# The last group's function on DVE instead of Pool, the question for the general path asked earlier, the wait for the last store moved

## The diff under test

The last iteration of DVE, ACT and Pool is taken out of the loop over groups. For the last group DVE makes the linear line itself from `Z` (`tensor_scalar`), adds the first hinge, takes the four steps, and makes the three closing operations; Pool has nothing of the last group. PE and ACT have an order of their own for it. Of the small block (the "question"), the six operations of L1734 to L1739 stand in `capacity_kept`, ahead of the first chunk, the two of L1741 and L1742 in `capacity_flag`, behind it, and the matmul in PE's order. The wait for the last store goes from the end of the first block to the sync engine's branch of the general block.

```diff
@@ gpsimd: the loop
                         if g >= 3:
                             close(m0 - 1)
+                        if g > NG:
+                            break
                         pair(m0)
...
-                close(NG * NC - 1)
@@ sync, first block
-                sp.wait_ge(out_stored, NG * 16 + 16)
@@ sync, general block
+                sp.wait_ge(out_stored, NG * 16 + 16)
                 with if_open(sp):
@@ tensor
                 pe.wait_ge(z_ready, NG * G4)
-                out_matmuls(m0 - 2, NC - 2, NG - 2)
                 function(m0, 0, 1)
                 function(m0, 0, 0)
+                pe.wait_ge(cand_used, units)
+                pe.wait_ge(o_steps, 6)
+                pe.matmul(PS[0][0:1, 0:P], S[2][:, 0:1], ident[:, :], start=True, stop=True).then_inc(o_sum, 1)
+                out_matmuls(m0 - 2, NC - 2, NG - 2)
                 out_matmuls(m0 - 1, NC - 1, NG - 2)
+                function(m0 + 1, 1, 1)
+                function(m0 + 1, 1, 0)
                 for c in range(NC):
-                    if c + 1 < NC:
-                        function(m0 + c + 1, c + 1, 1)
-                        function(m0 + c + 1, c + 1, 0)
+                    if c + 2 < NC:
+                        function(m0 + c + 2, c + 2, 1)
+                        function(m0 + c + 2, c + 2, 0)
                     out_matmuls(m0 + c, c, NG - 1)
@@ scalar
-                for g in range(NG + 2):
+                for g in range(NG + 1):
                     iteration(g)
+                m0 = (NG - 1) * NC
+                act.wait_ge(z_ready, NG * G4)
+                lines_of(m0, 0, 1, ENTRIES)
+                gate(m0, 0)
+                gelu_and_half(m0, 0)
+                for c in range(1, NC):
+                    gate(m0 + c, c)
+                    gelu_and_half(m0 + c, c)
+                    lines_of(m0 + c, c, 1, ENTRIES)
@@ vector
+                def capacity_kept():
...
+                    dve.drain()
+                    dve.wait_ge(bm_read, (NG - 1) * FILLS + F_ROWS + 1)
...
+                def capacity_flag(link):
+                    dve.wait_ge(o_sum, 1)
...
+                def last_function(c):
+                    m0 = (NG - 1) * NC
+                    m, lines_before = m0 + c, m0 * ENTRIES + c * (ENTRIES - 1)
+                    a, e, s = acc[m % 2], gelu[m % 2], gates[m % 2]
+                    hinge = ring[m % 2 * ENTRIES + 1:(m % 2 + 1) * ENTRIES]
+                    dve.wait_ge(z_ready, NG * G4)
+                    dve.wait_ge(merged, m - 1)
+                    dve.tensor_scalar(a, Z[c], A0[:, c:c + 1], K0[:, c:c + 1], ALU.mult, ALU.add).then_inc(linear_made, 1)
+                    dve.wait_ge(linear_made, c + 1)
+                    dve.wait_ge(lined, lines_before + 1)
+                    dve.tensor_tensor(a, a, hinge[0], ALU.add).then_inc(paired, 1)
+                    for n in range(STEPS):
...
+                        dve.scalar_tensor_tensor(a, hinge[n + 1], HS[:, n + 1, c:c + 1], a, ALU.mult, ALU.add).then_inc(stepped, 1)
+                    if c == 0:
+                        finish(NG - 2)
...
+                    dve.wait_ge(gelu_ready, m + 1)
+                    dve.tensor_tensor(a, a, e, ALU.subtract).then_inc(differed, 1)
...
+                    dve.wait_ge(gate_ready, m + 1)
+                    dve.tensor_tensor(a, a, s, ALU.mult).then_inc(gated, 1)
...
+                    dve.wait_ge(out_summed, m - 1)
+                    dve.tensor_tensor(G[m % 2], a, e, ALU.add).then_inc(merged, 1)
...
-                for g in range(NG + 2):
+                for g in range(NG + 1):
                     iteration(g)
+                link = capacity_kept()
+                for c in range(NC):
+                    last_function(c)
+                    if c == 0:
+                        capacity_flag(link)
                 finish(NG - 1)
-        with nc.Block() as block:
-            o_steps, o_sum = sem("o_steps"), sem("o_sum")
...
@@ vector, general block
                 with if_open(dve):
+                    dve.wait_ge(out_stored, NG * 16 + 16)
```

More of the change, by code:

```diff
@@ L1131, in build @@
         gelu = [carve(GW) for _ in range(2)]
-        gate = [carve(GW) for _ in range(2)]
+        gates = [carve(GW) for _ in range(2)]
         acc = [carve(GW) for _ in range(2)]
@@ L1179, in build @@
         xna_ready, y_made = sem("xna_ready"), sem("y_made")
+        o_steps, o_sum, linear_made = sem("o_steps"), sem("o_sum"), sem("linear_made")
         ENTRIES, STEPS = HINGES + 1, HINGES - 1
@@ L1240, in close @@
                 def close(m):
-                    a, e, s = acc[m % 2], gelu[m % 2], gate[m % 2]
+                    a, e, s = acc[m % 2], gelu[m % 2], gates[m % 2]
                     pool.wait_ge(stepped, m * STEPS + STEPS)
@@ L1464, in normalised, with lines_of, gate, gelu_and_half @@
                     last.then_inc(xna_ready, 1)
+                def lines_of(m, c, i0, i1):
+                    for i in range(i0, i1):
+                        dst = ring[m % 2 * ENTRIES + i]
+                        if i < 2:
+                            wait(act, paired, m - 1)
+                        else:
+                            wait(act, stepped, (m - 2) * STEPS + i - 1)
+                        if i == 0:
+                            last = act.activation(dst, Z[c], ACT.Identity, bias=K0[:, c:c + 1], scale=A0[:, c:c + 1])
+                        else:
+                            last = act.activation(dst, Z[c], ACT.Relu, bias=HO[:, i - 1, c:c + 1], scale=HW[:, i - 1, c:c + 1])
+                        last.then_inc(lined, 1)
+                def gate(m, c):
+                    act.wait_ge(fn_summed[1], m + 1)
+                    wait(act, gated, m - 1)
+                    act.activation(gates[m % 2], BFN[1][:, :], ACT.Tanh, bias=bgh[:, c:c + 1], scale=0.5).then_inc(tanh_ready, 1)
+                def gelu_and_half(m, c):
+                    act.wait_ge(fn_summed[0], m + 1)
+                    wait(act, merged, m - 1)
+                    act.activation(gelu[m % 2], BFN[0][:, :], ACT.Gelu, bias=PT[:, bc_at + c:bc_at + c + 1]).then_inc(gelu_ready, 1)
+                    act.wait_ge(tanh_ready, m + 1)
+                    act.activation(gates[m % 2], gates[m % 2], ACT.Identity, bias=half[:, 0:1], scale=0.5).then_inc(gate_ready, 1)
                 def iteration(g):
@@ L1469, in lines @@
                     def lines(c, i0, i1):
[L1471 to L1484, removed]
-                    def gate_of(c):
[L1487 to L1492, removed]
-                    def gelu_of(c):
[L1495 to L1502, removed]
+                        if g >= 2:
+                            lines_of(m0 + c, c, i0, i1)
+                    def gate_of(c):
+                        if g >= 2:
+                            gate(m0 + c, c)
+                    def gelu_of(c):
+                        if g >= 2:
+                            gelu_and_half(m0 + c, c)
                     slots = 1 <= g <= NG
@@ L1710, in iteration @@
                         step(g, 3, 3)
+                def capacity_kept():
+                    link = Chain(dve, o_steps)
+                    left = resto.rearrange("p (g k) -> p g k", k=8)[:, :, 0]
+                    bounds = taken.rearrange("p (g k) -> p g k", k=2)
+                    dve.drain()
+                    dve.wait_ge(bm_read, (NG - 1) * FILLS + F_ROWS + 1)
+                    link(dve.tensor_tensor(OPEN[:, :], left, bounds[:, :, 1], ALU.is_gt))
+                    link(dve.tensor_tensor(OPEN[:, :], OPEN[:, :], bounds[:, :, 0], ALU.mult))
+                    link(dve.tensor_scalar(S[0], PMALL[:, :], float(P), None, ALU.is_gt))
+                    link(dve.tensor_reduce(S[1][:, 0:1], S[0], AX.X, ALU.max))
+                    link(dve.tensor_reduce(S[1][:, 1:2], OPEN[:, :], AX.X, ALU.max))
+                    link(dve.scalar_tensor_tensor(S[2][:, 0:1], S[1][:, 0:1], over[:, :], S[1][:, 1:2], ALU.max, ALU.max))
+                    return link
@@ new lines, in capacity_flag @@
+                def capacity_flag(link):
+                    dve.wait_ge(o_sum, 1)
+                    link(dve.tensor_reduce(S[3][0:1, 0:1], PS[0][0:1, 0:P], AX.X, ALU.max))
+                    link(dve.tensor_scalar(flag2[0:1, 0:1], S[3][0:1, 0:1], 0.0, None, ALU.is_gt))
+                def last_function(c):
+                    m0 = (NG - 1) * NC
+                    m, lines_before = m0 + c, m0 * ENTRIES + c * (ENTRIES - 1)
+                    a, e, s = acc[m % 2], gelu[m % 2], gates[m % 2]
+                    hinge = ring[m % 2 * ENTRIES + 1:(m % 2 + 1) * ENTRIES]
[6 more added lines that the diff above has]
+                    for n in range(STEPS):
+                        dve.wait_ge(lined, lines_before + n + 2)
+                        if n == 0:
+                            dve.wait_ge(paired, m + 1)
+                        else:
+                            dve.wait_ge(stepped, m * STEPS + n)
```

(25 more changed lines are left out.)

## The program it belongs to

```python
t = jnp.max(xx[:, None, :] + Wt[None, :, :], axis=-1) + bt
z = t[:, :, None]
cvx = jnp.max(z * sl_cvx[None] + of_cvx[None], axis=-1)
ccv = jnp.min(z * sl_ccv[None] + of_ccv[None], axis=-1)
trop = s * cvx + (1.0 - s) * ccv
classical = jax.nn.gelu(xf @ Wc + bc, approximate=False)
g = jax.nn.sigmoid(xf @ Wg + bg)
fused = g * trop + (1.0 - g) * classical
out = fused @ Wd + bd
```

## The kernel as it stood

| what | us |
|---|---|
| median of 3 runs (lowest, highest) | 1678.17 (1677.93, 1678.49) |
| profiled execution: its own time | 1678.43 |
| profiled execution: span of the trace | 1676.7 |
| PE busy | 1418.2 |
| DVE busy | 1302.1 |
| ACT busy | 968.7 |
| Pool busy | 407.8 |

### Its profile

The page is one execution under the profiler, slowest core; times in us unless marked ns, Lnnn a source line. Parts: engine busy times, 40 slices in busy tenths (PEclk is TensorE's granted clock), DMA queues, the critical chain, the costliest instruction groups (busy, mean ns, idle before and its releaser), DMA issues. The chain is left out here.

```text
span 1676.7 us, 21945 instructions
## 1 busy us (share of the span) xinstructions
PE 1418.2 (85%) x6987; PEld 794.3 (47%) x7073; DVE 1302.1 (78%) x2941; ACT 968.7 (58%) x1460; POOL 407.8 (24%) x325
## 2 busy tenths in 40 slices
PE   1984999999997967978988988888888888889874
PEld 1763566666664733434444444444444444444442
DVE  7788554454453779889999999999998999999865
ACT  4741333323334634477678678677677687687675
POOL 4000000000000110034334333333333333333455
PEclk9995999999997979999999999999999999999986
DMA  4410000000000000000000000000000000000000
GB/s 123 108 52 1 1 1 1 1 1 1 1 1 1 1 1 1 1 1 7 1 7 7 1 7 7 1 7 6 3 7 1 7 7 1 7 7 1 7 7 14
DMA packets 27440, 17.39 MB, mean 10 GB/s; under 512 B 3242, under 2 KB 25018, under 8 KB 27322
## 3 DMA queue, kind: packets, MB, share of 16 engines
q1 hardware_dynamic: 25210, 11.75, 2.5%
q10 hardware_dynamic: 2112, 4.19, 0.9%
HBM read 11.74 MB, written 4.19 MB: 10 GB/s over the span
## 5 line engine op out<-in xcount | busy, mean ns | idle before, releaser
L1299 PE MATMUL ps<-WP,work 128*128 128x512 bf16 x2218 | 564.3, 383 | 85.3 <-ACT work L1442 23.5
L1299 PEld LDWEIGHTS ps<-WP,work 128*128 128x128 bf16 x2304 | 206.8, 98 | 377.9 <-DVE work L1622 70.9
L833 ACT ACTIVATE work<-ps,c,sc 128x512 f32<-128x512 f32 x128 | 99.5, 778 | 243.7 <-PE ps L792 242.4
L855 DVE SCALAR_TENSOR_TENSOR work<-ps,nc,WB 128x512 f32<-128x512 f32 x128 | 95.9, 751 | 157.9 <-PE ps L797 157.2
L1622 DVE SCALAR_TENSOR_TENSOR work<-ps,work 128x512 f32<-128x512 f32 x240 | 178.5, 744 | 19.5 <-ACT work L1454 6.2
L1622 DVE SCALAR_TENSOR_TENSOR EX<-ps,work,EX 128x512 f32<-128x512 f32 x224 | 167.1, 746 | 28.4 <-PE ps L1299 13.8
L1622 DVE SCALAR_TENSOR_TENSOR M<-ps,work,M 128x512 f32<-128x512 f32 x224 | 167.0, 746 | 21.6 <-PE ps L1299 11.4
L1245 POOL TENSOR_TENSOR work<-work 128x512 f32<-128x512 f32 x64 | 83.0, 1297 | 377.4 <-DVE work L1635 377.4
L1440 ACT ACTIVATE work<-ps,work 128x1024 bf16<-128x1024 bf16 x96 | 106.8, 1113 | 99.0 <-PE ps L1279 99.0
L804 PEld LDWEIGHTS ps<-Wo,work 128*128 128x128 f32 x1024 | 133.0, 191 | 59.0 <-issue 50.9
L1238 POOL TENSOR_TENSOR work<-EX 128x512 f32<-128x512 f32 x64 | 82.8, 1294 | 259.8 <-ACT EX L1483 259.5
(11 more groups left out here) (298 smaller groups left out, 2227.4 us busy)
## 6 DMA issues: line engine op xcount, KB each, us to landing
work<-in_adj_dram SPq DMA_DIRECT2D x16, 256.0 KB, 3.0
out_dram<-work SPq DMA_DIRECT2D x16, 256.0 KB, 2.3
W<-in_L_ffn_W_dram SPq DMA_DIRECT2D x2, 512.0 KB
Wo<-in_L_ffn_Wo_dram SPq DMA_DIRECT2D x1, 512.0 KB
WtS<-in_L_ffn_Wt_dram SPq DMA_DIRECT2D x1, 256.0 KB
Wc<-in_L_ffn_Wc_dram SPq DMA_DIRECT2D x1, 256.0 KB
Wg<-in_L_ffn_Wg_dram SPq DMA_DIRECT2D x1, 256.0 KB
Wd<-in_L_ffn_Wd_dram SPq DMA_DIRECT2D x1, 256.0 KB
```

The lines of the kernel that those rows point to most:

```text
L833: act.activation(h1[e % 2], PS[1 + e % 2][:, :], ACT.Relu, bias=c1[:, e:e + 1], scale=sc1[:, e:e + 1]).then_inc(h1_ready, 1)
L855: dve.scalar_tensor_tensor(h2[e % 2].rearrange("p (t n) -> p t n", n=P), PS[3 + e % 2][:, :].rearrange("p (t n) -> p t n", n=P), nc2[:, e: ...
L1299: last = pe.matmul(PS[u % CB4][:, :], OHT[q % 2][:, k * P:(k + 1) * P], WP[:, part, :], start=(part == 0), stop=(part == 2))
```

## On the chip

The edit hardly moved the run time (-0.42%).

The changed kernel takes 1671.51 us (median of 6 runs, 1670.49 to 1673.07) against 1678.35 us before: a ratio of 0.9958, 95% interval 0.9946 to 0.9969, about 7 us less. The profiled execution took 1672.13 us, with a span of 1670.3 us. The last copy into Z, which opens the last group's function, ends 0.28 us earlier than before, so nearly the whole difference arises behind it.

A forecast was written before the change was run, and what follows sets the result against it. DVE's chain was to bound the last group's function, 29.8 us against 32.6 (2.8 us won); with 2.8 us more at the kernel's end, 5.6 us together, giving 1672.5 us, between 1669.3 and 1675.3.

The forecast's parts named there:

- 2.8 us to the function of the last group: Last group's function, with DVE the chain's one engine: 29.8 us against 32.6, so about 2.8 us won.
- 2.8 us to the end of the kernel: Kernel's end: the question's 2.6 us vanish and a little of the blocks' ends lies under the store, 2.8 us won.
- the store stays in series: Kernel's end: sync engine reads the flag only after the store (2.8 us with the block's end), so little is hidden.
- the last 4.1 us of the kernel: From the question's end to the end of the span: these 4.1 us were to stay nearly whole.
- a chunk on DVE at 6.9 us: Last group: four steps 3.32 us, four tensor_tensor about 0.69 us each, the linear line and small gaps; 27.6 us for four chunks.
- an estimate of 0.65: Linear line on DVE: 0.65 us for 512 columns, estimated from a row of 0.34 us for 128.
- perhaps 0.5 us for this wait: In DVE's chain: perhaps 0.5 us waiting for the previous group's matmuls, before its sum with X (0.7 us).
- the question's first six operations: Start of the last group on DVE: they fall where DVE would wait for Z anyway.
- The feared way to the other side: Chunks 1 to 3: ACT's late gate and gelu idle DVE 2 to 3 us each, time about 1680 us; slower: 0.06.
- The reason that I gave: Last group: ACT should keep ahead, since its hinges for a chunk take less than DVE's steps (3.32 us).

## Looking back

### Why the prediction was right, and where two terms of it were off

The forecast was 1672.5 us and the kernel took 1671.51, 7 us less than before. The direction and the size came out, but of two terms one was too large and one too small for the profiled execution, and they partly cancelled: I gave 2.8 us to the function of the last group (here from the last copy into Z to the end of the last sum with X) and 2.8 us to the end of the kernel; the two traces show 1.53 and 4.59 us. That the sum came so close is in part luck.

**The main cause.** Most of the gain, 4.59 of the 6.4 us between the two spans, lies in the tail behind the last sum with X. Before, three things stood there one behind the other: the store with its block's end (2.8 us), the question (2.5 us) and the general block (4.1 us). Now only the general block is left, and the store lies under it. Moving the question forward and moving the wait for the store are both needed for that: with the wait put back the tail was 6.45 us instead of 4.80, with the question put back 7.63, with both put back 9.62, against 9.39 before the change.

**The step that failed: that the store stays in series, with only "a little of the blocks' ends" under it, "for the sync engine reads the flag only after the store".** The forecast left nearly all of the store's 2.8 us ahead of the last 4.1 us of the kernel, a tail of 6.6 us where 4.80 was measured. Those 4.1 us did stay nearly whole (from DVE's read of the flag to the end of the span 3.6 us before, 4.0 us now), but DVE's read now comes 0.8 us after the last sum and not after the store. I took the sync engine for the last to arrive. It was not: it drained at 1668.3 us, DVE at 1670.0. DVE and ACT read the flag and branch past the whole general path, and reach the closing drain 3.0 and 2.7 us after their branches; with the wait moved they set out while the store is in flight, so the store lies under their jump and not in front of it. With the wait for the store alone put back the tail was 1.65 us longer. With the general path's instructions left out, the two were through in 0.1 to 0.2 us, the tail fell from 4.80 to 3.00 us, and only then did the store set the end.

**What the jump waits for.** Between the branches of ACT and DVE (1666.9 and 1667.0 us) and their drains, three packets of instructions moved in the changed kernel, two on one queue and one on another: the first began at 1667.77 and the last ended at 1669.29 us, shortly ahead of the drains at 1669.6 and 1670.0. (The view below has a fourth, which began at 1670.19, behind the drains.) The five other traces with the general path in place, that of the kernel before among them, show the same three in the same place; with the path left out there was none. "Runtime: NRT & Kernel Launch" in the Trainium skill, section "Instruction fetch mechanics", says that a taken branch to a target outside the instructions already fetched has to wait for a DMA fetch. The traces agree: the jumps of 2.7 to 3.0 us and the instruction packets come and go together. One thing is left open: PE skips its part of the path too, and was at its drain 0.4 us after its branch; why it was not held up no run shows. The DMA view of the changed kernel, 1664 to 1670.3 us (queue, kind: packets, MB, share):

```profile
q1 hardware_dynamic: 528, 0.26, 14.3%
q14 instruction: 3, 0.02, 1.4%
q8 instruction: 1, 0.02, 1.1%
```

and with the general path left out, 1664 to 1669 us:

```profile
q1 hardware_dynamic: 528, 0.26, 17.7%
```

**Right: a chunk on DVE at 6.9 us.** It took 6.85 us: four steps in 3.32 us, four tensor_tensor at 0.69 us each and the linear line at 0.54 us, against an estimate of 0.65. That a cost taken from rows of the same form carries over so well is the reason why the direction was safe. The new function alone, with the kernel's end as before, ran at a ratio of 0.9982 (0.9973 to 0.9991), about 3 us less.

**Mis-sized in the profiled execution: the first chunk.** Of the 2.8 us forecast for the function the profiled execution kept 1.53. DVE stood 1.00 us for the previous group's output products, which took 2.82 us while PE's granted clock averaged 0.65 of full speed. In four other kernels with the same function, whose clock there was 0.83 to 1.00, DVE did not wait and the function took 32.6 to 32.8 us, 2.6 to 2.8 us less than the 35.39 us of before, whose clock in that stretch was 0.92. In the one other trace with a low clock (0.68, the new function with the kernel's end as before) DVE waited 0.96 us and the function took 33.60 us. So the forecast fits the executions with a quick clock. Its sum had perhaps 0.5 us for this wait; the wait was 1.00 and 0.96 us with a slow clock and nothing with a quick one. No run set the clock; that it makes the wait is read from the output products, 2.82 us long in the slow trace and 2.05 us in a quick one with the same order of PE. With PE's old order put back the clock was full throughout this stretch, and DVE came to the second chunk 9.29 us after the last copy into Z, against 9.28 us with the new order at a clock of 0.90; whether the new order exposes the function more to a slow clock stays open.

Also, the forecast put the question's first six operations where DVE would wait for Z anyway. They ended at 1633.03 us, 1.4 us behind the last copy into Z, because two of them grew beside Pool. That cost little: with the question put back behind the function, the function took 32.59 us, against 32.77 us with the wait for the store put back and the question ahead.

**The feared way to the other side did not come.** ACT's gate and gelu ahead of the hinges of chunks 1 to 3 were to make DVE idle 2 to 3 us a chunk. The first hinge of chunk 1 came just in time (ACT ended it at 1642.48, DVE began to add it at 1642.59), and chunks 2 and 3 had no wait. It was close in chunk 1: where the question was put back behind the function, DVE waited there for ACT, 0.36 us with the store's wait moved and 0.62 us with it as before. The reason that I gave was also not right: ACT's hinges for a chunk do not take less than DVE's steps, but 3.63 us against 3.32. ACT kept up because its whole chunk, gate and gelu included, took about 5.3 us (from 1645.21 to 1650.48, gate to gate) against DVE's 6.85.

### What to carry to other kernels

Look at the end of a kernel by arrivals: list when each engine reaches the closing drain, and shorten the way of the last one only. A wait for a last store belongs behind everything that other engines can do meanwhile, a jump over unused code above all. A gain that crosses PE's slow clock should be reckoned at either level, for the function here came out 1.1 us apart between two traces of the same work (33.86 and 32.77 us).

### What the runs showed of the hardware that I had not expected

- Leaving a branch behind was not free for DVE and ACT with the general path to skip: 2.9 us on DVE in the kernel before (branch at 1673.5, drain at 1676.4), 3.0 us in the changed one, 0.2 us with a single instruction to skip. For PE it was 0.4 us with the path in place.
- Reading the flag took DVE 0.65 us and ACT 0.52 us while the store ran, against 0.32 and 0.28 us in the kernel before, where the store had landed.
- Two of the question's small DVE operations, both with two inputs from SBUF, became long beside Pool: 1.13 us for 128x16 elements instead of 0.18, ending at 1631.66, within 0.1 us of Pool's operation (1630.33 + 1.29 = 1631.62), and 0.65 us instead of 0.22, ending at 1633.03 beside one of Pool's that ended at 1633.01. The Trainium skill's page "SBUF — State Buffer", section "SBUF: two separate sides", describes a pair of ports that a GpSimd operation and a DVE operation with two SBUF inputs lock against each other for a whole instruction. The trace agrees with it by the ends that coincide. Moving the question away saved little there: with the question behind the function the linear line itself took 1.65 us, beside a Pool operation, instead of 0.55.
- The clock granted to TensorE fell to 0.50, its level of 1.2 GHz, at about the last copy into Z in the traces of six of the seven kernels; PE had been waiting for DVE between its transposes before (1.03 us ahead of the last eight). In the seventh, with PE's old order, it stayed at 1.00, the level of 2.4 GHz, after the same wait of 1.03 us; the kernel before has that order too and fell to 0.50.
